# Second expert stage: a second PSUM bank for the spread gate, logits in the bank of the transposes, ranks in three operations, and y copied ahead of the next Silu

**Trace summary.** How to read it: one execution, slowest core, us unless ns; L and a number is a source line. 1 busy time by engine, 2 the same in 40 slices (tenths; PEclk the granted TensorE clock), 3 DMA queues, 4 the chain that set the end, 5 groups by cost and what they waited for, 6 DMA issues and landing times. The chain is left out here.

```text
span 1665.4 us, 31030 instructions
## 1 busy us (share of the span) xinstructions
PE 1371.1 (82%) x9378; PEld 994.9 (60%) x9441; DVE 1192.8 (72%) x2853; ACT 810.6 (49%) x1510; POOL 568.7 (34%) x925
## 2 busy tenths in 40 slices
PE   3899999998988888459995488888889369989897
PEld 2677677676766666337773366666666246555564
DVE  4788888777787778368884476667667177877775
ACT  1566676665554555247774154455445233333331
POOL 5000001145566666534333455565554200000000
PEclk9999999999999999679998799999999679999999
DMA  5333421112211221134443212122210300000000
GB/s 195 101 108 94 127 89 48 46 46 52 55 45 47 57 51 43 34 108 142 142 145 113 63 46 57 37 58 54 54 44 23 113 21 1 19 19 20 19 25 13
DMA packets 113921, 107.16 MB, mean 64 GB/s; under 512 B 21328, under 2 KB 93328, under 8 KB 113552
## 3 DMA queue, kind: packets, MB, share of 16 engines
q1 hardware_dynamic: 105600, 89.89, 19.6%
q0 software_dynamic: 4672, 11.54, 2.3%
q10 hardware_dynamic: 3536, 4.34, 0.8%
HBM read 47.40 MB, written 37.36 MB: 51 GB/s over the span
## 5 line engine op out<-in xcount | busy, mean ns | idle before, releaser
L922 DVE TENSOR_REDUCE ab_neg_max<-ab_ps_max 128x2 f32<-128x512 f32 (+1 forms) x448 | 298.7, 685 | 95.1 <-PE ab_ps_max L657 57.8
L829 ACT ACTIVATE ab_probs<-ab_ps_exp 128x512 f32<-128x512 f32 (+1 forms) x512 | 271.6, 543 | 143.3 <-PE ab_ps_exp L637 71.9
L657 PE MATMUL ab_ps_max<-k_blocks,ab_q_stack 128*128 128x512 f32 x448 | 219.9, 494 | 20.1 <-DMA k_blocks<-ab_k_stack 16.0
L639 PE MATMUL ab_ps_exp<-ab_q_shift,k_blocks 128*128 128x256 f32 x768 | 208.4, 327 | 1.1 <-ACT ab_probs L829 0.8
L922 DVE TENSOR_REDUCE c_neg_max<-c_ps_max 128x2 f32<-128x512 f32 (+1 forms) x192 | 127.6, 686 | 77.4 <-PE c_ps_max L662 54.7
L829 ACT ACTIVATE c_probs<-c_ps_exp 128x384 f32<-128x384 f32 x256 | 121.6, 490 | 83.2 <-PE c_ps_exp L637 80.6
L639 PEld LDWEIGHTS ab_ps_exp<-ab_q_shift,k_blocks 128*128 128x128 f32 x768 | 148.2, 196 | 16.7 <-issue 3.8
L1524 ACT ACTIVATE e_hidden<-e_ps_h 128x512 f32<-128x512 f32 (+1 forms) x104 | 62.1, 597 | 196.5 <-PE e_ps_h L1414 196.4
L657 PEld LDWEIGHTS ab_ps_max<-k_blocks,ab_q_stack 128*128 128x128 f32 x448 | 89.1, 200 | 59.8 <-DVE ab_neg_max L922 33.4
L1391 POOL TENSOR_TENSOR e_rstd<-e_var_eps,e_neg_half 128x4 f32<-128x4 f32 x8 | 8.1, 1010 | 332.0 <-DVE e_var_eps L1601 332.0
L1442 PE MATMUL e_ps_y<-e_scaled,e_w_out 128*128 128x512 f32 (+1 forms) x208 | 106.5, 595 | 8.4 <-ACT e_y_t L1550 8.4
(11 more groups left out here) (330 smaller groups left out, 3500.3 us busy)
## 6 DMA issues: line engine op xcount, KB each, us to landing
routing_slots_x<-ab_zeros SPq DMA_DIRECT2D x64, 284.0 KB, 3.2
e_w_raw<-in_r_weights SPq DMA_DIRECT2D x23, 514.5 KB, 4.1
k_blocks<-ab_k_stack SPq DMA_DIRECT2D x64, 128.0 KB, 2.5
k_blocks<-c_k_stack SPq DMA_DIRECT2D x64, 128.0 KB, 2.6
e_x_in<-routing_slots_x SPq DMA_DIRECT2D x23, 256.0 KB, 2.6
routing_slots_y<-e_y_rows SPq DMA_DIRECT2D x23, 256.0 KB, 2.0
k_blocks<-ab_k_stack SPq DMA_DIRECT2D x128, 32.0 KB, 2.0
after_stage<-ab_y_out SPq DMA_DIRECT2D x32, 128.0 KB
```

The lines of the kernel that those rows point to most:

```text
L639: ins = pe.matmul(bank[:, kt * S:kt * S + S], keys, m.q_shift[:, b.r, G, :], start=(kt == 0), stop=True, skip_group_check=True)
L657: ins = pe.matmul(bank, queries, blocks, start=True, stop=not causal, skip_group_check=True)
L829: act.activation(m.probs[:, h % (2 * WG), 0:b.layer.EW], ps_exp[:, h % 2, 0:b.layer.EW], ACT.Exp, scale=SCALE).then_inc(exp_done, 1)
L922: dve.tensor_reduce(m.neg_max[:, qt, GH * G + heads.start:GH * G + heads.stop], ps_max[:, n % 2, :].rearrange("p (h k) -> p h k", h=nh), A ...
```

**Timings so far.**

| what | value |
|---|---|
| time, median of three | 1663.69 us |
| the profiled execution | 1667.06 us |
| its span | 1665.4 us |
| TensorE busy, whole span | 1371.1 us (82%) |
| VectorE busy, whole span | 1192.8 us (72%) |
| 1340 to 1380 us: TensorE, VectorE, ScalarE busy | 31.95, 30.60, 14.47 us, clock 0.88 |
| 1380 to 1420 us | 37.38, 30.88, 13.22 us, clock 1.00 |
| 1500 to 1540 us | 36.69, 31.55, 12.65 us, clock 1.00 |
| 1580 to 1620 us | 37.13, 31.83, 13.24 us, clock 1.00 |

**Task.**

```python
logits = jnp.einsum('nh,eh->ne', x, gate_w)
scores = jax.nn.sigmoid(logits)
sb = scores + gate_bias
gs = sb.reshape(n, G, E // G)                          # 4 groups of 4 experts
group_scores = jnp.sum(jax.lax.top_k(gs, 2)[0], axis=-1)
_, gidx = jax.lax.top_k(group_scores, TOPK_G)          # the best 2 groups
gmask = jnp.sum(jax.nn.one_hot(gidx, G, dtype=sb.dtype), axis=1)
emask = jnp.repeat(gmask, E // G, axis=-1)
masked = jnp.where(emask > 0, sb, -jnp.inf)
_, tidx = jax.lax.top_k(masked, TOPK)                  # the best 4 experts
w = jnp.take_along_axis(scores, tidx, axis=1)
w = w / (jnp.sum(w, axis=-1, keepdims=True) + 1e-20) * SCALE
combine = jnp.zeros((n, E)).at[jnp.arange(n)[:, None], tidx].add(w)
g = jnp.einsum('nh,eih->nei', x, w1)
u = jnp.einsum('nh,eih->nei', x, w3)
hact = jax.nn.silu(g) * u * combine[:, :, None]
y = jnp.einsum('nei,ehi->nh', hact, w2)
shared = jnp.einsum('ni,hi->nh', jax.nn.silu(x @ ws1.T) * (x @ ws3.T), ws2)
x = _layernorm(x + y + shared)
```

**Change tried.** The spread gate gets two PSUM banks that alternate, and TensorE waits only for the `scale` of one chunk earlier than before. The bank comes from the logits, which now lie in the first columns of the bank of the transposes. Their readers and writers are ordered by two more waits of TensorE, and ScalarE's Sigmoid reads the logits in PSUM without VectorE's copy. The rank of an expert was the count of greater ones plus the count of equal ones with a lower number, in five operations. Now it is one subtraction, one comparison with a table that holds 0 or -1.2e-38, and the sum. ScalarE copies the old batch's y before, not after, the Silu of slot 2. Seven side jobs have new slots, and the ranks take three slots.

```diff
-SLOTS_2 = {"split": (2, 12, 12, 12), "stats": 0, "norm": 0, "turn_x": 0, "route": 1, "score": 2, "turn_y": 4, "stats_y": 5, "rank": 6, "weigh": 11, "turn_gates": 12, "norm_y": 12}
+SLOTS_2 = {"split": (2, 12, 12, 12), "turn_x": 0, "route": 2, "score": 3, "turn_y": 6, "stats_y": 7, "rank": 6, "weigh": 9, "turn_gates": 12, "norm_y": 10}
...
-    CHAIN = 27 if gated else 13
+    CHAIN = 23 if gated else 13
...
-        ps_gate = psum("ps_gate", [P, 1 if gated else 2, TOK])
+        ps_gate = psum("ps_gate", [P, 2, TOK])
...
-        ps_logits = psum("ps_logits", [P, BT, E])
-        GR = 1 if gated else 2
+        if not gated:
+            ps_logits = psum("ps_logits", [P, BT, E])
+        else:
+            ps_logits = ps_turn[:, 0:BT * E].rearrange("p (t e) -> p t e", t=BT)
+        GR = 2
...
-                    if positive(count := b.counted(SCALED, g)):
+                    if positive(count := b.counted(SCALED, g - 1)):
                         pe.wait_ge(scaled_done, count)
...
                             pe.wait_ge(y_copied, old.counted(1, 1))
+                            if new.there():
+                                pe.wait_ge(score_done, new.counted(1, 1))
...
                         pe.wait_ge(xt_copied, new.counted(1, 1))
+                        if gated:
+                            pe.wait_ge(lo_ready, new.counted(1, 1))
...
                 for s in range(chunks):
-                    if cur.there():
-                        activate(cur, s)
-                        if not gated and s % per_gate == 1:
-                            copy_gate(cur, s // per_gate)
                     if gated and s == BEHIND and old.there():
...
                         act.activation(y_t[:], ps_y[:, 0, :], ACT.Copy).then_inc(y_copied, 1)
+                    if cur.there():
+                        activate(cur, s)
+                        if not gated and s % per_gate == 1:
+                            copy_gate(cur, s // per_gate)
...
-                        act.wait_ge(to_score, new.counted(1, 1))
-                        act.activation(shifted[:], logits[:], ACT.Sigmoid).then_inc(score_done, 1)
+                        act.wait_ge(routed, new.counted(1, 1))
+                        if positive(count := new.counted(1, 0)):
+                            act.wait_ge(rows_ready, count)
+                        act.activation(shifted[:], ps_logits, ACT.Sigmoid).then_inc(score_done, 1)
...
+                ties = before[:, 0:n, 0:n].unsqueeze(1).to_broadcast(shape)
                 if 0 in parts:
                     dve.wait_ge(chained, links.made())
-                    dve.tensor_tensor(gt, others, own, ALU.is_gt).then_inc(chained, 1)
+                    dve.tensor_tensor(gt, others, own, ALU.subtract).then_inc(chained, 1)
                     links.next()
                 if 1 in parts:
-                    dve.tensor_tensor(eq, others, own, ALU.is_equal).then_inc(chained, 1)
+                    dve.wait_ge(chained, links.made())
+                    dve.tensor_tensor(gt, gt, ties, ALU.is_gt).then_inc(chained, 1)
                     links.next()
                 if 2 in parts:
-                    dve.wait_ge(chained, links.made())
-                    dve.tensor_tensor(eq, eq, before[:, 0:n, 0:n].unsqueeze(1).to_broadcast(shape), ALU.mult).then_inc(chained, 1)
-                    links.next()
-                if 3 in parts:
-                    dve.wait_ge(chained, links.made())
-                    dve.tensor_tensor(gt, gt, eq, ALU.add).then_inc(chained, 1)
-                    links.next()
-                if 4 in parts:
                     dve.wait_ge(chained, links.made())
                     dve.tensor_reduce(out, gt, AX.X, ALU.add).then_inc(chained, 1)
...
-                dve.tensor_tensor(scaled[:, place(c), :], mixed[:, place(c), :], ps_gate[:, 0, :], ALU.mult).then_inc(scaled_done, 1)
+                dve.tensor_tensor(scaled[:, place(c), :], mixed[:, place(c), :], ps_gate[:, c % GR, :], ALU.mult).then_inc(scaled_done, 1)
...
-                    if s == slots["route"] + 1 and new.there():
+                    if not gated and s == slots["route"] + 1 and new.there():
                         route_first(new, links)
...
-                    if slots["rank"] <= s < slots["rank"] + 5 and new.there():
+                    if slots["rank"] <= s < slots["rank"] + 3 and new.there():
                         rank_of(logits[:], E, BT, rank[:], links, [s - slots["rank"]])
```

More of the change, by code:

```diff
@@ L36 @@
 MASKED = -1e30
+TIE = -1.2e-38
 VCOLS = 40 * H
@@ L1263, in expert_stage @@
         greater = sb("greater", [P, BT, E, E])
-        equal = sb("equal", [P, BT, E, E])
         rank = sb("rank", [P, BT, E])
@@ L1607, in norm_apply, with rank_of @@
                                       ALU.subtract, ALU.mult).then_inc(s_done, 1)
-            def rank_of(values, n, outer, out, links, parts=range(5)):
+            def rank_of(values, n, outer, out, links, parts=range(3)):
                 shape = [P, outer, n, n]
                 gt = greater.rearrange("p t e f -> p (t e f)")[:, 0:outer * n * n].rearrange("p (t e f) -> p t e f", t=outer, e=n)
-                eq = equal.rearrange("p t e f -> p (t e f)")[:, 0:outer * n * n].rearrange("p (t e f) -> p t e f", t=outer, e=n)
                 others, own = values.unsqueeze(2).to_broadcast(shape), values.unsqueeze(3).to_broadcast(shape)
+                ties = before[:, 0:n, 0:n].unsqueeze(1).to_broadcast(shape)
                 if 0 in parts:
                     dve.wait_ge(chained, links.made())
-                    dve.tensor_tensor(gt, others, own, ALU.is_gt).then_inc(chained, 1)
+                    dve.tensor_tensor(gt, others, own, ALU.subtract).then_inc(chained, 1)
                     links.next()
                 if 1 in parts:
-                    dve.tensor_tensor(eq, others, own, ALU.is_equal).then_inc(chained, 1)
+                    dve.wait_ge(chained, links.made())
+                    dve.tensor_tensor(gt, gt, ties, ALU.is_gt).then_inc(chained, 1)
                     links.next()
                 if 2 in parts:
-                    dve.wait_ge(chained, links.made())
-                    dve.tensor_tensor(eq, eq, before[:, 0:n, 0:n].unsqueeze(1).to_broadcast(shape), ALU.mult).then_inc(chained, 1)
-                    links.next()
-                if 3 in parts:
-                    dve.wait_ge(chained, links.made())
-                    dve.tensor_tensor(gt, gt, eq, ALU.add).then_inc(chained, 1)
-                    links.next()
-                if 4 in parts:
                     dve.wait_ge(chained, links.made())
@@ L1798, in step @@
                         dve.tensor_tensor(x_lo[:, new.r], ps_turn[:], x_hi[:, new.r].bitcast(F32), ALU.subtract).then_inc(lo_ready, 1)
-                    if s == slots["route"] + 1 and new.there():
+                    if not gated and s == slots["route"] + 1 and new.there():
                         route_first(new, links)
+                    if gated and s == slots["route"] and new.i is None and new.c == 0 and new.there():
+                        dve.wait_ge(loaded, LOADED)
                     if gated and s == slots["score"] + 1 and new.there():
@@ L2279, in expert_layout @@
     out = {"first": first, "second": second, "gate": np.ascontiguousarray(gate_t), "wide": wide, "sel": sel,
-           "ident": np.eye(P, dtype=np.float32), "before": np.broadcast_to(np.tri(E, k=-1, dtype=np.float32), (P, E, E)).copy(),
+           "ident": np.eye(P, dtype=np.float32), "before": np.broadcast_to(np.tri(E, k=-1, dtype=np.float32) * TIE, (P, E, E)).copy(),
            "gate_bias": np.zeros((P, E), np.float32), "b_hidden": np.zeros((P, chunks), np.float32), "b_out": np.zeros((P, E), np.float32)}
```

**Forecast.** The prediction took TensorE to bound the expert stage, with VectorE close behind. It summed 3 us (first turn), 7 us (copy of y) and 4 us (gate and ranks) to 14 us, for 1650 us, range 1641 to 1659 us.

**Outcome.** The kernel now needs 1.5% less time.

The kernel after takes 1638.88 us (median of four, 1637.26 to 1641.48), beside 1664.29 us for the kernel before (1661.57 to 1666.19). The ratio is 0.985, with a 95% interval of 0.983 to 0.987, so the change wins about 25 us. The span of the profiled execution is 1639.8 us.

What follows compares the result with a forecast made beforehand.

Steps and rivals of the forecast that it cites:

- The copy of y: First second product of a turn: the early copy removes its stall, about 1 us in each of seven turns, 7 us.
- The first turn: Routing of the first batch, where nothing else runs: some 3 us of saved VectorE time lie on the path.
- The gate and the ranks: Second gate bank and fewer rank operations in the expert stage: 0.5 us a turn over eight turns, 4 us.
- The pile in slot 7: New slot 7: rank operation, residual sum and statistics take about 3.8 us on VectorE; a 2 to 3 us stall stays.

**Why the prediction was right in its direction and too small in its size.**

The prediction said 1650 us, in a range of 1641 to 1659 us, and faster with a chance of 0.91. The kernel took 1638.88 us against 1664.29 us, faster, and 2 us below the range: 25 us won where 14 us were forecast.

**The main cause.** TensorE bounds this stage, and what the change removes are its stalls: a turn, in which one batch runs through its 13 slots, fell from 39.0 to 36.4 us, over seven turns 18.1 of the 25.6 us between the two profiled spans. No part does this alone. On the kernel before, the early copy of y won 7 us (ratio 0.9958), the three-operation ranks won 6 us (0.9965), and the second gate bank with its slots won nothing that can be measured (1 us, 0.9994). Alone they sum to 14 us; together they win 25 us. The 11 us between are won by the parts together. Seen from the other side, one part taken out of the changed kernel cost 12 us (y copied late, 0.9921), 10 us (five rank operations, 0.9911) and 22 us (one gate bank, 0.998), 44 us for a change that is worth 25 us.

**Which parts need each other.** It is above all the second bank, room for one more gate in PSUM, where TensorE's products land, that makes the other two worth more. Bank and early y win 15 us together (0.9911) and 8 us as a sum. Bank and short ranks win 13 us together (0.9921) and 7 us as a sum. With two banks in place, early y and short ranks nearly add up: 14 and 12 us on top of the bank's 1 us, against 25 us. Part of this is the clock, as the kernel with the second bank alone and the one with bank and short ranks each lost an estimated 3.2 us in two falls of the granted clock. A second gate bank lets TensorE run further ahead while VectorE is late. How much of the lateness VectorE makes good is a matter of small margins. With a rank operation in each slot VectorE's rows come back every 2.33 us, where TensorE's come back every 2.48 us, so it regains only 0.15 us a slot. With two banks and five rank operations the sum and the statistics of slot 7 still stopped the second product for up to 1.6 us a turn and the gate rows came 1.1 us late. With three operations and one bank in the change's slots, a rank, the sum and the statistics stopped TensorE for 2.0 us a turn, and the turn took 39.3 us. But one bank is not slow in itself: with the ranks moved to slots 8 to 10, the weights to 11 and the norm to 12, the kernel with one bank won 17 us (0.9898).

**The copy of y: right.** The prediction gave 7 us for the stall in which TensorE waits for ScalarE's copy of y, about 1 us in each of seven turns, and alone the early copy won 7 us (interval 4 to 10 us). In the changed kernel it is worth 12 us, of which an estimated 3.2 us are two falls of the clock that come back with the late copy. Its stall is 1.2 to 1.3 us long and lies where VectorE is idle, so nothing hides it; without the second bank and with five rank operations the gate's wait took some of it over (8.6 us of waits from 1390 to 1590 us became 10.7 us).

**The first turn: right.** The term was 3 us for the routing of the first batch, where nothing else runs. It got 3.6 us shorter, and 2.8 us shorter with the three-operation ranks alone.

**The gate and the ranks: this step failed.** The prediction gave them 0.5 us in each of eight turns, 4 us, because it expected a stall of 2 to 3 us to stay behind the rank, sum and statistics of slot 7. They won about 11 us over seven turns, 18.1 us less y's 7, and up to 2.65 us more behind the last of these turns. Two things were sized wrong.

- The pile in slot 7. The prediction counted 3.8 us of side work there, with 1.1 us of room. The trace has 3.33 us from start to start (1508.93 to 1512.26 us). The two products take 0.60 us each from start to start and not 0.68 us, which leaves 2.48 - 1.20 = 1.3 us of room. The stall that stayed was 1.47 us, with 0.29 us more behind the weights of slot 9, and the turn lies 1.2 us above the 35.2 us of the best kernel measured.
- The price of a wait. TensorE's idle time apart from the wait for y fell from 22.7 - 7.2 = 15.5 us to 11.8 us over the seven turns. That is 0.5 us a turn, as forecast. But a wait costs more than its idle time: in the kernel before, a slot with a gate wait of 0.64 us took 3.39 us where a slot without one took 2.48 us, 0.27 us more than the wait. The modelled busy time of TensorE fell by 7.1 us for about as many matmuls. The kernel before has 29 waits for the gate, y and x in this stretch and the changed one 13 waits, all for VectorE, so by an estimate 16 x 0.27 = 4.3 us of the 7.1 us are of this sort. Where the other 3 us lie is open.

That slot 7 is what is left to win was seen rightly. With the ranks moved to slots 8 to 10, and the weights and the norm behind them, the kernel took 1633.66 us, with a turn of 35.2 us.

**The sum of the parts: the deeper fault.** The terms were sized one by one and added. The parts alone do sum to 14 us, as forecast, but each with an interval of about 2 to 3 us to either side, so that the exact agreement is luck; and that sum was not the effect of the change. Undoing a part can also cost clock. With one gate bank the granted clock went from 1.00 to 0.50 (2.4 to 1.2 GHz) in the 4 us behind a wait of 2.0 us, and three of six stretches of 40 us showed 0.96, an estimated 4.8 us in all. The kernels before and after show no such fall in those stretches, so this is part of what undoing a part costs, and of the 1 us that the bank won alone, and not of the 25 us themselves.

**What the trace says beside a rule.** The Trainium skill, Perfetto Trace Analysis, section Matmuls, advises to let independent groups of matmuls rotate through different PSUM banks, so that their evacuation overlaps the next group. The traces agree only with a condition: the rotation was worth 1 us or nothing with five rank operations and a late copy of y, and 13 us where the ranks were short, y early and slot 7 not crowded (ratios 0.9898 and 0.9819, 1646.03 against 1633.66 us).

What stays open is how much of the 11 us is clock and how much is lag made good, since the falls were read in one execution of each kernel. The slots moved with the parts: the place of the logits and the sigmoid straight from PSUM were not run by themselves.

**What to carry to other kernels.**

Where TensorE and VectorE are close in work per slot, list for each slot what each engine has to do and how far one may lag behind the other. Here a second buffer was worth 1 us by itself, 13 us once the side work was short and spread, and 22 us in slots that had been filled with it in mind, so size buffer, work and placement together and not as a sum. Price work and waits by the distance between starts, and not by the length or the idle time of one row. After such a change look for the fullest slot: moving the ranks out of it, and the weights and the norm behind them, won 5 us more.

**What the runs showed of the hardware.**

- The granted TensorE clock can fall from 1.00 to 0.50 (2.4 to 1.2 GHz) behind a single short wait. With one gate bank it was 1.00 up to 1524 us and 0.50 in the 2 us from 1526 us on, behind a wait of 2.0 us for VectorE that ended at 1524.10 us; such a wait came in six turns, and the clock fell behind it in three. It also fell behind a wait of 1.18 us for the copy of y, which was followed by the eight small matmuls of the logits; but the kernel before has waits of 1.2 and 1.3 us in six turns and no fall from 1380 to 1620 us. The Trainium skill, Perfetto Trace Analysis, section Matmul Optimizations, says that the engine scales its power with its utilization and that matmuls should come back to back. These runs agree in so far as these falls came behind a wait; by an estimate from the 0.96 of a stretch of 40 us, each cost about 1.6 us beside the wait.
- A comparison, a subtraction and a sum over 128x1024 float32 on VectorE took the same time, 1216 to 1218 ns and 1210 or 1211 ns for the sum, so that for the ranks only their number counted.
- Rows of VectorE that follow each other without a wait overlap by about 0.08 us. A `scale`, a `mix` and a rank operation last 0.68 + 0.69 + 1.22 = 2.59 us by their rows, and the same operation came back after 2.33 us (five rank operations in the changed kernel, starts at 1520.88, 1523.21 and 1525.54 us).
